# Splitting five weight sections on GpSimd instead of ScalarE and VectorE, in a four-layer graph network

## Chip, cores and metric

One Trainium2 chip, all 8 cores, each with 8 of the 64 graphs and the whole set of weights. There is no communication between cores. The metric is the device time of the slowest core in microseconds (us); lower is better.

## What is computed

Four graph layers in a row, each followed by a residual and a layer norm without weights. Cut to what matters:

```python
x = _layernorm(x + _L0(x, adj, ...))   # three hops: relu(x W0 + T x W1 + T T x W2 + b), T from exp(leaky_relu(.)) * adj
x = _layernorm(x + _L1(x, adj, ...))   # 8 heads: Xp = x Wp + bp; relu(tanh(adj * (Xp C) Xp^T) Xp)
x = _layernorm(x + _L2(x, adj, ...))   # qk = x Wqk; w = softmax(sum(scores * adj)); w * (x Wv)
x = _layernorm(x + _L3(x, adj, ...))   # three GCN layers: adj (x W1) + b1, relu, W2, relu, W3 + b3
```

x is 64 x 128 x 256 and adj 64 x 128 x 128, both float32.

## The kernel before

A core works on four lanes (l0 to l3) of two graphs each; a lane has its own tiles in SBUF and two PSUM banks. Every engine's program is a list of calls written out by hand (`a_...` for the first two layers, `b_...` and `c_...` for the third and fourth, `norm_...` for the layer norms), and the engines meet through semaphores alone, so the order on an engine is the order in the code. The transfers into SBUF that matter here are all issued by SyncE (SP), one after the other.

The products with weights are made to float32 precision out of three matmuls in the shorter format fp32r: high times low, low times high and high times high (`product`, L350 to L352). So each weight has to be split once: `w_hi` is `w_raw` rounded to fp32r, `w_lo` is `w_raw - w_hi`. The weights lie side by side in `w_raw`, in eight sections: 0 to 2 for the first layer, 3 for the second (512 columns), 4 for the third (768 columns), 5, 6 and 7 for the fourth (512 each). Before the change `split_weights(n)` on ScalarE makes `w_hi` (L855) as soon as the section's transfer has landed, and `lo_of_weights(n)` on VectorE makes `w_lo` (L1075) after it. Both are calls in the lists; TensorE waits for both in `has_weights(n)`, ahead of the first product with that section. Activations are split in the same way (`xa_hi` and `xa_lo`, L1146, and others).

GpSimd does little: at the start it fills constants, then `split_bias` makes the high and low part of some bias rows (a copy, L1435, of 128x512 and a subtraction, L1439, of 32x512), and from then on it only makes the reciprocal root of a layer norm, `norm_scale(n, t)` (a power, L1429, of 128x2), for norm n of lane t. VectorE gives it the variance (`norm_eps`, L1107) and takes the result in `norm_rows` (L1114), whose output TensorE transposes (`a_x1t`, `b_x2t`, L373).

Other names that come up: `a_z` adds the two attention terms and makes the leaky relu, `zrelu` (L1166, from SBUF alone); `a_exp` is ScalarE's exponential; `a_alpha` multiplies it with adj (L1173, from SBUF alone); `a_rsum` sums its rows on TensorE (L436); `a_rrec` (L1180), `a_rt` (L444) and `a_trans` (L1185) normalise; `a_scores` is TensorE's score product (L515) and, on VectorE, its product with adj (L1195); `a_tanh`, `a_xht`, `a_xp` and `a_xpt` belong to the second layer (`a_xp` on TensorE is L499).

Of the kernel before, what the change touches and what calls it, by code (L numbers as in the profile page):

```python
# [16 lines left out]
F32 = mybir.dt.float32  # L17
F32R = mybir.dt.float32r
ALU = mybir.AluOpType
# [139 lines left out]
def build(nc, x, xT, aT, wraw, wvT, bk, cT, out):  # L159
    with ExitStack() as ctx:  # L160
        def sb(name, shape, dt=F32):
            return ctx.enter_context(nc.sbuf_tensor(name, shape, dt))

        def sem(name):
            return ctx.enter_context(nc.semaphore(name))


        w_raw = sb("w_raw", [P, W_END])
        w_hi = sb("w_hi", [P, W_END], F32R)
        w_lo = sb("w_lo", [P, W_END], F32R)  # L170
# [23 lines left out]
        w_loaded = [None, None] + [sem(f"w{n}_loaded") for n in range(2, 8)]  # L194
        w_hi_ready = [sem(f"w{n}_hi_ready") for n in range(8)]
        w_lo_ready = [sem(f"w{n}_lo_ready") for n in range(8)]
# [11 lines left out]
        bias_ready = sem("bias_ready")  # L208
# [74 lines left out]
        sections = list(zip(edges, edges[1:]))  # L283
# [547 lines left out]
        def _(act):  # L831
# [8 lines left out]
            def split_weights(n, part=None):  # L840
                a, b = sections[n]
                high, raw = w_hi[:, a:b], w_raw[:, a:b]
                if n > 1:

                    act.wait_ge(w_loaded[n], 16)
                elif part < C:

                    act.wait_ge(chunk_loaded[n][part], 16)
                    a += part * (Y2W if n else D)
                    high, raw = w_hi[:, a:a + D], w_raw[:, a:a + D]  # L850
                else:

                    act.wait_ge(wva_sb, 1)
                    high, raw = (w.rearrange("p (c w) -> p c w", c=C)[:, :, D:Y2W] for w in (high, raw))
                act.activation(high, raw, copy).then_inc(w_hi_ready[n], 1)  # L855
# [21 lines left out]
            def a_y2(t):  # L877

                act.wait_ge(y2_mm, t.at(G))
                act.activation(t.y2, t.side[:, :, 0:Y2W], copy).then_inc(y2_ready, 1)  # L880
# [9 lines left out]
            def a_x1_hi(t):  # L890
                evacuate(t.x1_hi, 1, x1t_mm, x1_hi_ready, t)

            def a_xpt(t):

                act.wait_ge(xpt_mm, t.at(1))
                for m in range(C):
                    op = act.activation(t.xp_t[:, m], t.half(0, m), ident_f, bias=bp_c[:, m:m + 1])
                op.then_inc(xpt_ready, 1)
# [4 lines left out]
            def a_xht(t):  # L903
                evacuate(t.xh_t, 1, xht_mm, xht_ready, t)
# [10 lines left out]
            def b_x2_hi(t):  # L915
                evacuate(t.x2_hi, 1, x2t_mm, x2_hi_ready, t)
# [57 lines left out]
            xa_hi(l3)  # L974
            a_exp(l1)
            a_y2(l2)
            split_weights(3)
            split_weights(4)
            a_y2(l3)
            a_zed(l0)  # L980
            a_exp(l2)
# [3 lines left out]
            a_x1_hi(l0)  # L985
            a_zed(l3)
            a_xpt(l0)
            split_weights(6)
            a_x1_hi(l1)
            a_xct(l0)  # L990
            a_xp(l0)
            a_xpt(l1)
            split_weights(5)
            a_x1_hi(l2)
            a_xp(l1)
            a_xct(l1)
# [13 lines left out]
            a_xp(l3)  # L1010
            a_xct(l3)
            b_x2_hi(l0)
            split_weights(7)
            a_xht(l2)
            a_tanh(l3, 0)
            b_qk(l0)
# [47 lines left out]
        def _(dve):  # L1064
            def lo_of_weights(n, part=None):
                a, b = sections[n]
                low, high, raw = w_lo[:, a:b], w_hi[:, a:b].bitcast(F32), w_raw[:, a:b]
                if part is not None and part < C:
                    one = slice(part * (b - a) // C, part * (b - a) // C + D)
                    low, high, raw = (w[:, one] for w in (low, high, raw))  # L1070
                elif part == C:
                    low, high, raw = (w.rearrange("p (c w) -> p c w", c=C)[:, :, D:Y2W] for w in (low, high, raw))

                dve.wait_ge(w_hi_ready[n], 1 if part is None else part + 1)
                dve.tensor_tensor(low, raw, high, ALU.subtract).then_inc(w_lo_ready[n], 1)  # L1075
# [27 lines left out]
            def norm_eps(n, t, graphs=range(G)):  # L1103
                part = slice(graphs[0], graphs[-1] + 1)

                dve.wait_ge(mv_ready[n], norm_step(n, t, graphs))
                dve.tensor_scalar(t.ve[n][:, part], t.mv[n][:, part, 1], EPS, None, ALU.add).then_inc(ve_ready[n], 1)  # L1107
# [10 lines left out]
            def a_sum(n, t):  # L1118

                mm, x_in = ((h_mm, t.xa), (xh_mm, t.x1))[n]  # L1120
                if n == 0:

                    dve.wait_ge(x_loaded[t.n], 16)

                dve.wait_ge(mm, t.at(1))
                dve.scalar_tensor_tensor(t.ya, t.bank(0).rearrange("p (b d) -> p b d", b=G), 0.0, x_in,
                                         ALU.max, ALU.add).then_inc(y_ready[n], 1)
# [54 lines left out]
            def a_trans(t):  # L1182

                dve.wait_ge(rt_mm, t.at(1))
                dve.tensor_tensor(t.trans, t.alpha, t.side[:, 0, 0:G * P].rearrange("p (b n) -> p b n", b=G),  # L1185
                                  ALU.mult).then_inc(trans_ready, 1)

            def a_x1_lo(t):
                lo_part(t.x1_lo, t.x1_hi, 1, x1_hi_ready, x1_lo_ready, t)
# [9 lines left out]
            def b_x2_lo(t):  # L1199
                lo_part(t.x2_lo, t.x2_hi, 1, x2_hi_ready, x2_lo_ready, t)  # L1200
# [9 lines left out]
            def c_wmin(t):  # L1210

                dve.wait_ge(wt_mm, t.at(1))
                dve.tensor_reduce(t.wmin[:], t.ps[:, :, D:D + P], AX_X, ALU.min).then_inc(wmin_ready, 1)
# [61 lines left out]
            norm_aggr(0, l0)  # L1275
            a_rrec(l2)
            norm_eps(0, l0)
            lo_of_weights(3)
            a_trans(l2)
            norm_rows(0, l0)  # L1280
            a_rrec(l3)
# [8 lines left out]
            norm_eps(0, l1)  # L1290
            norm_rows(0, l1)
            a_x1_lo(l1)
            lo_of_weights(6)
            a_sum(0, l3)
            norm_eps(0, l2)
            lo_of_weights(4)
            norm_rows(0, l2)
            norm_stats(0, l3)
            a_scores(l0, 0)
# [6 lines left out]
            a_x1_lo(l3)  # L1306
            a_scores(l1, 1)
            a_scores(l2, 0)
            lo_of_weights(5)
            a_sum(1, l0)  # L1310
            norm_stats(1, l0)
            norm_aggr(1, l0)
# [16 lines left out]
            c_wsum(l0)  # L1329
            b_x2_lo(l1)  # L1330
            c_wmin(l0)
            lo_of_weights(7)
            b_x2_lo(l2)
            c_wnorm(l0)
            c_weigh(l0)
# [87 lines left out]
        @block.gpsimd  # L1423
        def _(pool):
            def norm_scale(n, t, graphs=range(G)):
                part = slice(graphs[0], graphs[-1] + 1)

                pool.wait_ge(ve_ready[n], t.at(G, graphs[-1] + 1) if n == 3 else t.at(1))
                pool.tensor_tensor(t.rs[n][:, part], t.ve[n][:, part], neg_half[:, part], ALU.pow)\  # L1429
                    .then_inc(rs_ready[n], 1)  # L1430

            def split_bias():

                pool.wait_ge(bias_loaded, 16 * 2)
                pool.tensor_copy(bias_rows[:], bias_raw[:]).then_inc(bias_hi_ready, 1)  # L1435

                pool.wait_ge(bias_hi_ready, 1)
                low = slice(DH, 2 * DH)
                pool.tensor_tensor(bias_rows[low, :], bias_raw[low, :], bias_rows[low, :].bitcast(F32),  # L1439
                                   ALU.subtract).then_inc(bias_ready, 1)  # L1440

            def start():
                pool.memset(act_seed[:], 0.0).then_inc(seed_ready, 1)
                pool.memset(ident[:], 0.0).then_inc(consts, 1)
                pool.memset(ones[:], 1.0).then_inc(consts, 1)
                pool.memset(neg_half[:], -0.5).then_inc(consts, 1)
                pool.memset(bias_raw[:], 0.0).then_inc(bias_zeroed, 1)

                pool.wait_ge(consts, 3)
                pool.affine_select(out=ident[:], in_=ident[:], compare_op=ALU.not_equal, fill=1.0, base=0,  # L1450
                                   pattern=[[-1, P]], channel_multiplier=1).then_inc(ident_ready, 1)
                pool.tensor_copy(ones_r[:], ones[:]).then_inc(consts, 1)
                pool.memset(c_t[:], 0.0).then_inc(c_zeroed, 1)

            start()
            split_bias()
            norm_scale(0, l0)
            norm_scale(0, l1)
            norm_scale(0, l2)
            norm_scale(0, l3)  # L1460
            norm_scale(1, l0)
            norm_scale(1, l1)
            norm_scale(1, l2)
            norm_scale(2, l0)
            norm_scale(1, l3)
            norm_scale(2, l1)
            norm_scale(2, l2)
            norm_scale(2, l3)
            norm_scale(3, l0, [0])
            norm_scale(3, l0, [1])  # L1470
            norm_scale(3, l1, [0])
            norm_scale(3, l1, [1])
            norm_scale(3, l2, [0])
            norm_scale(3, l2, [1])
            norm_scale(3, l3, [0])
            norm_scale(3, l3, [1])
# [49 lines left out]
```

## Time and profile before

| | before |
|---|---|
| time, median of 3 runs | 119.56 us (118.38 to 119.88) |
| the profiled execution | 118.45 us; its span on the slowest core, 3, 116.7 us |
| spans of the 8 cores | 116.0 to 116.7 us |
| TensorE busy | 108.0 us (93%) |
| VectorE busy | 83.5 us (72%) |
| ScalarE busy | 63.0 us (54%) |
| GpSimd busy | 18.1 us (15%), 34 instructions |
| transfers | all input has landed by about 24 us |

The span goes from the first to the last instruction; the time has 1.75 us more around it. Busy shares are means over stages with different limits, so what a change is worth is read from the stage where it acts. A start is when the engine took the instruction up: one that is held by another engine inside its execution shows that as a longer duration, not as a wait.

### The profile page before, as it was taken

To read this page: it belongs to the slowest core of one execution; us is meant where nothing else is said; L and a number is where in the kernel's file an instruction comes from. 1 tells how busy PE (TensorE), PEld (TensorE's weight loads), DVE (VectorE), ACT (ScalarE), POOL (GpSimd) and SP (SyncE) were. 2 spreads that over 40 slices of the span, in tenths; PEclk is the share of its full clock that TensorE was granted. 3 is DMA by queue.
4 is the path that set the end of the run, shared out by engine and by line. 5 is a ranking of instruction groups with operands and counts; after the bars stand their busy time and mean duration, and the time that the engine had idled before them with its cause. 6 is when DMAs were issued, how large, how long until landed. Compare 5 with 4: busy or idle time off the path is not lost.

```text
span 116.7 us, 2478 instructions; the slowest of 8 cores (116.0 to 116.7 us)
## 1 busy us (share of the span) xinstructions
PE 108.0 (93%) x944; PEld 99.7 (85%) x944; DVE 83.5 (72%) x252; ACT 63.0 (54%) x142; POOL 18.1 (15%) x34
## 2 busy tenths in 40 slices
PE   5989999999999999999999999999989999999900
PEld 5989989999999997978987868989979999999700
DVE  0415895068866479944999999988989972479990
ACT  2715640733043557596958377138759687967200
POOL 6000700000302040200022020220130100014260
PEclk9999999999999999999999999999999999999996
DMA  2998999500000000000000000000000000002204
GB/s 73 208 263 249 336 268 191 189 0 3 0 0 6 0 0 8 0 0 6 0 0 0 6 0 0 0 0 6 3 0 0 0 6 0 0 0 87 93 15 164
DMA packets 5462, 6.35 MB, mean 54 GB/s; under 512 B 838, under 2 KB 4166, under 8 KB 5452
## 3 DMA queue, kind: packets, MB, share of 16 engines
q1 hardware_dynamic: 5020, 5.68, 16.8%
q10 hardware_dynamic: 432, 0.53, 2.0%
q8 instruction: 7, 0.11, 0.4%
q14 instruction: 3, 0.02, 0.1%
HBM read 5.16 MB, written 1.05 MB: 53 GB/s over the span
## 4 chain that ended last, share of the span: by engine, by line
PE 45%; DVE 28%; DMA 7%; ACT 5%; POOL 5%; issue 4%; SPq 2%; POOLq 1%; DVEq 0%
DMA w_raw<-in_wraw 7%; PE ps L350 5%; DVE space L1114 5%; PE ps L352 5%; PE ps L351 5%; POOL rs L1429 5%; DVE st L1091 4%; PE ps L380 4%; DVE space L1195 4%; PE ps L515 3%; PE ps L451 3%; PE ps L473 2%; DVE space L1244 2%; DVE space L1226 2%; PE ps L373 2%
## 5 line engine op out<-in xcount | busy, mean ns | idle before, releaser
L1429 POOL TENSOR_TENSOR rs<-ve,neg_half 128x2 f32<-128x2 f32 (+1 forms) x20 | 14.0, 701 | 85.4 <-DVE ve L1107 85.4
L350 PE MATMUL ps<-w_hi,split 128*128 128x256 f32 (+2 forms) x64 | 20.5, 320 | 0.0
L351 PE MATMUL ps<-w_lo,split 128*128 128x256 f32 (+2 forms) x64 | 18.9, 295 | 0.0
L352 PE MATMUL ps<-w_hi,split 128*128 128x256 f32 (+2 forms) x64 | 18.8, 294 | 0.0
L860 ACT ACTIVATE space<-ps 128x512 f32<-128x512 f32 x20 | 11.7, 596 | 11.8 <-PE ps L451 7.7
L1114 DVE TENSOR_SCALAR space<-space,mv,rs 128x256 f32<-128x256 f32 x32 | 11.9, 407 | 2.8 <-POOL rs L1429 2.5
L1091 DVE BATCH_NORM_STATS2 st<-space 128x6 f32<-128x256 f32 x32 | 12.4, 418 | 0.3
L350 PEld LDWEIGHTS ps<-w_hi,split 128*128 128x128 f32 x64 | 12.2, 191 | 0.3 <-issue 0.2
L351 PEld LDWEIGHTS ps<-w_lo,split 128*128 128x128 f32 x64 | 12.1, 190 | 0.2
L352 PEld LDWEIGHTS ps<-w_hi,split 128*128 128x128 f32 x64 | 12.1, 189 | 0.0
L1195 DVE TENSOR_TENSOR space<-ps,space 128x1024 f32<-128x1024 f32 x8 | 9.6, 1217 | 2.9 <-PE ps L515 2.9
L913 ACT ACTIVATE space<-space 128x1024 f32<-128x1024 f32 x8 | 8.4, 1056 | 3.9 <-DVE space L1195 3.8
L1080 DVE TENSOR_TENSOR split<-ps,split 128x512 fp32r<-128x512 f32 x12 | 8.2, 686 | 2.9 <-ACT split L860 2.9
L350 PE MATMUL ps<-split,w_lo 128*128 128x256 f32 x32 | 9.8, 307 | 0.1
L860 ACT ACTIVATE split<-ps 128x512 fp32r<-128x512 f32 x12 | 7.2, 598 | 3.6 <-PE ps L373 2.1
L380 PE MATMUL ps<-space 128*128 128x128 f32 x64 | 8.7, 279 | 0.4 <-ACT space L860 0.3
L352 PE MATMUL ps<-split,w_hi 128*128 128x256 f32 x32 | 9.0, 281 | 0.0
L351 PE MATMUL ps<-split,w_hi 128*128 128x256 f32 x32 | 9.0, 281 | 0.0
L1075 DVE TENSOR_TENSOR w_lo<-w_raw,w_hi 128x512 fp32r<-128x512 f32 (+3 forms) x11 | 6.5, 593 | 3.1 <-ACT w_hi L855 3.1
L515 PEld LDWEIGHTS ps<-space 32*128 32x128 f32 x128 | 7.3, 186 | 1.4 <-issue 0.8
L1238 DVE TENSOR_TENSOR split<-space,split 128x512 fp32r<-128x512 f32 x8 | 5.5, 687 | 4.2 <-ACT split L940 3.4
L515 PE MATMUL ps<-space 32*128 32x128 f32 x128 | 8.5, 283 | 0.0
(95 smaller groups left out, 241.6 us busy)
## 6 DMA issues: line engine op xcount, KB each, us to landing
w_raw<-in_wraw SPq DMA_DIRECT2D x5, 256.0 KB, 7.3
space<-in_x SPq DMA_DIRECT2D x4, 256.0 KB, 6.1
out<-space SPq DMA_DIRECT2D x8, 128.0 KB, 1.9
space<-in_xT SPq DMA_DIRECT2D x3, 256.0 KB, 7.5
space<-in_aT SPq DMA_DIRECT2D x4, 128.0 KB, 7.1
w_raw<-in_wraw SPq DMA_DIRECT2D x1, 384.0 KB, 7.0
wv_cols<-in_wvT ACTq DMA_DIRECT2D x1, 262.5 KB, 6.5
w_raw<-in_wraw ACTq DMA_DIRECT2D x2, 128.0 KB, 3.6
```

Of the source, the lines that this page charges most:

```text
L350: pe.matmul(dst, left[1], right[0], start=start, stop=False, skip_group_check=True)
L351: pe.matmul(dst, left[0], right[1], start=False, stop=False, skip_group_check=True)
L352: return pe.matmul(dst, left[0], right[0], start=False, stop=stop, skip_group_check=True)
L380: mm = pe.matmul(t.quarter(bank, c * G + b), rows[:, b, c * P:(c + 1) * P], t.adj[:, b, :], start=True, stop=True)
L515: mm = pe.matmul(t.quarter(q % 2, c * G + b), t.xp_t[rows_q, c, b, :], t.xc_t[rows_q, c, b, :], start=True, stop=True)
L860: act.activation(dst, t.bank(bank), copy).then_inc(ready, 1)
L913: act.activation(t.attn[:, q], t.attn[:, q], ACT.Tanh).then_inc(attn_ready, 1)
L1080: dve.tensor_tensor(dst, t.bank(bank), hi.bitcast(F32), ALU.subtract).then_inc(ready, 1)
L1091: op = dve.bn_stats(t.st[n][:, b, :], y[:, b, :])
L1114: op = dve.tensor_scalar(dst[:, b, :], y[:, b, :], t.mv[n][:, b, 0:1], t.rs[n][:, b:b + 1], ALU.subtract, ALU.mult)
L1195: dve.tensor_tensor(t.attn[:, 2 * k:2 * k + 2].rearrange("p q c b n -> p (q c) (b n)"), t.ps.rearrange("p q (c m) -> p (q c) m", c=C), adj ...
L1429: pool.tensor_tensor(t.rs[n][:, part], t.ve[n][:, part], neg_half[:, part], ALU.pow)\
```

## The change

GpSimd makes both parts of sections 3 to 7. The five calls of `split_weights` leave ScalarE's list, the five of `lo_of_weights` leave VectorE's, and GpSimd's list gets ten calls: sections 3, 4 and 5 behind `split_bias`, sections 6 and 7 between `norm_scale(0, l1)` and `norm_scale(0, l2)`. Nothing else is moved; sections 0 to 2 stay where they were. The new functions, cut from the diff:

```diff
@@ gpsimd
+            def hi_of_weights(n):
+                a, b = sections[n]
+                pool.wait_ge(bias_ready, 1)
+                pool.wait_ge(w_loaded[n], 16)
+                pool.tensor_copy(w_hi[:, a:b], w_raw[:, a:b]).then_inc(w_hi_ready[n], 1)
+
+            def lo_of_weights(n):
+                a, b = sections[n]
+                pool.wait_ge(w_hi_ready[n], 1)
+                pool.tensor_tensor(w_lo[:, a:b], w_raw[:, a:b], w_hi[:, a:b].bitcast(F32), ALU.subtract)\
+                    .then_inc(w_lo_ready[n], 1)
...
             split_bias()
+            hi_of_weights(3)
+            lo_of_weights(3)
+            hi_of_weights(4)
+            lo_of_weights(4)
+            hi_of_weights(5)
+            lo_of_weights(5)
             norm_scale(0, l0)
             norm_scale(0, l1)
+            hi_of_weights(6)
+            lo_of_weights(6)
+            hi_of_weights(7)
+            lo_of_weights(7)
             norm_scale(0, l2)
```

and of the lists on ScalarE and VectorE, of five removals each:

```diff
@@ scalar
             a_y2(l2)
-            split_weights(3)
-            split_weights(4)
             a_y2(l3)
...
@@ vector
             a_x1_lo(l1)
-            lo_of_weights(6)
             a_sum(0, l3)
             norm_eps(0, l2)
-            lo_of_weights(4)
             norm_rows(0, l2)
```

GpSimd's program from the bias rows to the first layer norms, before the change (`rs_0` to `rs_3` are the results of `norm_scale(0, ...)` for l0 to l3):

```order
L1435 CAST bias_rows<-bias_raw 128x512
L1439 TENSOR_TENSOR bias_rows<-bias_raw,bias_rows 32x512
L1429 TENSOR_TENSOR rs_0<-ve_0,neg_half 128x2
L1429 TENSOR_TENSOR rs_1<-ve_1,neg_half 128x2
L1429 TENSOR_TENSOR rs_2<-ve_2,neg_half 128x2
```

and the same place now:

```order
L1439 CAST bias_rows<-bias_raw 128x512
L1443 TENSOR_TENSOR bias_rows<-bias_raw,bias_rows 32x512
L1427 CAST w_hi<-w_raw 128x512
L1433 TENSOR_TENSOR w_lo<-w_raw,w_hi 128x512
L1427 CAST w_hi<-w_raw 128x768
L1433 TENSOR_TENSOR w_lo<-w_raw,w_hi 128x768
L1427 CAST w_hi<-w_raw 128x512
L1433 TENSOR_TENSOR w_lo<-w_raw,w_hi 128x512
L1419 TENSOR_TENSOR rs_0<-ve_0,neg_half 128x2
L1419 TENSOR_TENSOR rs_1<-ve_1,neg_half 128x2
```

Six instructions now stand ahead of `rs_0`; four more (sections 6 and 7) follow behind `rs_1`, ahead of `rs_2`.

VectorE's program around the first layer norm of l2, before the change (`ve_2` is what `norm_scale(0, l2)` reads, `st_3` the statistics of l3):

```order
L1080 TENSOR_TENSOR split_1<-ps,split_1 128x512
L1075 TENSOR_TENSOR w_lo<-w_raw,w_hi 128x512
L1126 SCALAR_TENSOR_TENSOR space<-ps,space 128x512
L1107 TENSOR_SCALAR ve_2<-mv_2 128x2
L1075 TENSOR_TENSOR w_lo<-w_raw,w_hi 128x768
L1114 TENSOR_SCALAR space<-space,mv_2,rs_2 128x256 x2
L1091 BN_STATS st_3<-space 128x6 x2
L1195 TENSOR_TENSOR space<-ps,space 128x1024
```

and now:

```order
L1075 TENSOR_TENSOR split_1<-ps,split_1 128x512
L1121 SCALAR_TENSOR_TENSOR space<-ps,space 128x512
L1102 TENSOR_SCALAR ve_2<-mv_2 128x2
L1109 TENSOR_SCALAR space<-space,mv_2,rs_2 128x256 x2
L1086 BN_STATS st_3<-space 128x6 x2
L1190 TENSOR_TENSOR space<-ps,space 128x1024
```

The two subtractions for sections 6 and 4 are gone, one ahead of `ve_2` and one behind it; the rest stands in the same order.

## Rows read from the trace of the kernel before

**Rows 1.** Busy time by stretch, core 3 (columns: stretch, length, each engine's busy us).

```profile
core 3: us, PE busy (x) PEld busy (x) DVE busy (x) ACT busy (x) POOL busy (x), PEclk, DMA share, GB/s
24.00:36.00 12.00, 12.00 (x83) 11.09 (x82) 9.50 (x29) 2.52 (x5) 1.09 (x1) 1.00 0.00 1
```

**Rows 2.** Spans and granted TensorE clock, of two cores.

```profile
core 3: 116.7 us, clock 0.992
core 4: 116.3 us, clock 0.997
```

**Rows 3.** Timeline of GpSimd, core 3: start, duration, instruction, wait before it.

```profile
11.80 0.61 POOL L1435 CAST bias_rows<-bias_raw 128x512 fp32r<-128x512 f32 x1 [9.37 <-DMA bias_raw<-in_bk]
12.50 1.61 POOL L1439 TENSOR_TENSOR bias_rows<-bias_raw,bias_rows 32x512 fp32r<-32x512 f32 x1
...
37.21 0.70 POOL L1429 TENSOR_TENSOR rs<-ve,neg_half 128x2 f32<-128x2 f32 x1 [6.89 <-DVE ve L1107]
42.26 1.33 POOL L1429 TENSOR_TENSOR rs<-ve,neg_half 128x2 f32<-128x2 f32 x1 [4.34 <-DVE ve L1107]
```

**Rows 4.** Timeline of VectorE, core 3.

```profile
11.97 0.99 DVE L1075 TENSOR_TENSOR w_lo<-w_raw,w_hi 128x512 fp32r<-128x512 f32 x1 [0.73 <-ACT w_hi L855]
12.88 1.24 DVE L1153 SCALAR_TENSOR_TENSOR z_const<-z_bias,wv_cols 128x1 f32<-128x1 f32 x1
...
15.94 0.42 DVE L1173 TENSOR_TENSOR space<-space 128x256 f32<-128x256 f32 x1
16.28 0.68 DVE L1146 TENSOR_TENSOR split<-space,split 128x512 fp32r<-128x512 f32 x1
16.88 0.42 DVE L1173 TENSOR_TENSOR space<-space 128x256 f32<-128x256 f32 x1
...
24.84 0.42 DVE L1166 SCALAR_TENSOR_TENSOR space<-space 128x256 f32<-128x256 f32 x1
...
26.11 0.42 DVE L1173 TENSOR_TENSOR space<-space 128x256 f32<-128x256 f32 x1
...
37.95 0.73 DVE L1114 TENSOR_SCALAR space<-space,mv,rs 128x256 f32<-128x256 f32 x2 [0.82 <-POOL rs L1429]
...
40.82 0.68 DVE L1075 TENSOR_TENSOR w_lo<-w_raw,w_hi 128x512 fp32r<-128x512 f32 x1
...
44.94 1.21 DVE L1195 TENSOR_TENSOR space<-ps,space 128x1024 f32<-128x1024 f32 x1
```

**Rows 5.** Timeline of GpSimd, core 0.

```profile
13.59 1.28 POOL L1439 TENSOR_TENSOR bias_rows<-bias_raw,bias_rows 32x512 fp32r<-32x512 f32 x1
```

**Rows 6.** Timeline of TensorE, core 3.

```profile
17.91 0.50 PE L436 MATMUL ps<-ones,space 128*128 128x1 f32 x4
...
26.78 0.50 PE L436 MATMUL ps<-ones,space 128*128 128x1 f32 x4
...
43.07 1.16 PE L515 MATMUL ps<-space 32*128 32x128 f32 x16
...
51.55 0.66 PE L499 MATMUL ps<-ident,space 128*128 128x128 f32 x4
```

**Rows 7.** Timeline of SyncE's transfer issues, core 3 (section 3, then 4 to 7).

```profile
9.04 0.76 SPq L311 DMA_DIRECT2D w_raw<-in_wraw  x1
14.24 2.02 SPq L311 DMA_DIRECT2D w_raw<-in_wraw  x4
```

**Rows 8.** Transfers of sections 3 and 4, core 3: size, us from issue to landing.

```profile
w_raw<-in_wraw SPq DMA_DIRECT2D x1, 256.0 KB, 6.9
w_raw<-in_wraw SPq DMA_DIRECT2D x1, 384.0 KB, 7.0
```

**Rows 9.** Timeline of SyncE's transfer issues, core 4 (sections 4 to 7).

```profile
14.35 1.90 SPq L311 DMA_DIRECT2D w_raw<-in_wraw  x4
```

**Rows 10.** Transfers of sections 3 and 4, core 4.

```profile
w_raw<-in_wraw SPq DMA_DIRECT2D x1, 256.0 KB, 6.7
w_raw<-in_wraw SPq DMA_DIRECT2D x1, 384.0 KB, 7.3
```

**Rows 11.** Timeline of VectorE, core 4.

```profile
24.46 0.42 DVE L1166 SCALAR_TENSOR_TENSOR space<-space 128x256 f32<-128x256 f32 x1
```

More of the change, by code:

```diff
@@ L987, in _ @@
             a_xpt(l0)
-            split_weights(6)
             a_x1_hi(l1)
@@ L992, in _ @@
             a_xpt(l1)
-            split_weights(5)
             a_x1_hi(l2)
@@ L1012, in _ @@
             b_x2_hi(l0)
-            split_weights(7)
             a_xht(l2)
@@ L1277, in _ @@
             norm_eps(0, l0)
-            lo_of_weights(3)
             a_trans(l2)
@@ L1308, in _ @@
             a_scores(l2, 0)
-            lo_of_weights(5)
             a_sum(1, l0)
@@ L1331, in _ @@
             c_wmin(l0)
-            lo_of_weights(7)
             b_x2_lo(l2)
```

## Prediction

> **What bounds the kernel now.** I read the busy times by stretch first, then the chain that ended last, then the rows of each engine where the change acts. TensorE is the bound of the first third: from 24 to 36 us it is busy for 12.00 of 12 us while VectorE has 9.50, ScalarE 2.52 and GpSimd 1.09 [rows 1]. Later TensorE still fills most of the time, but the chain leaves it for a piece that runs x1_lo(l1), w_lo of section 6 (40.82), a_sum(0, l3), then GpSimd's `rs` for l2 (42.26), norm_rows(0, l2) and a_scores (44.94) [rows 3, 4]. So VectorE work that is taken away can count around 41 us, and VectorE work that is made late before 30 us costs, because TensorE has no slack to give there. The slowest core is 3 with 116.7 us, core 4 has 116.3 [rows 2].
>
> **What is removed.** Five `w_hi` copies from ScalarE and five `w_lo` subtractions from VectorE. A 512-wide subtraction takes 0.68 us (that of section 6 at 40.82) [rows 4], so five, one of them half as wide again, are about 3.7 us of VectorE; most of it lies where VectorE waits anyway. ScalarE is not on the chain where its copies stand; I count nothing for them, and up to 0.2 us if one holds up an evacuation.
>
> **What is added, and its price.** Ten GpSimd instructions. The copy has a row of its own shape: 128x512 took 0.61 us [rows 3]. The subtraction has none on 128 partitions; the nearest are 32x512, 1.28 us undisturbed on core 0 [rows 5] and 1.61 on core 3 [rows 3]. Bounds: 1.15 us from below (what was left of the 1.61 after VectorE's instruction ended, next part), and four times that, 4.6 us, from above, if the time went with partitions. I take 1.28, since the copy of all 128 partitions needs no more than 0.61 for the same 512 columns. The Trainium skill speaks against the change here: GPSIMD Engine Reference, section Elementwise — side-by-side cycle accounting, has the two-input operation on GpSimd at 4497 ns for 2048 columns, about twice VectorE's. An estimate from it is 1.12 us for 512; by it the sum would be the same to 0.2 us, and the 4.6 would be out.
> For the 768-wide section 4 I scale by columns: copy 0.83, subtraction 1.86. From one GpSimd instruction to the next pass 0.09 us (12.41 to 12.50) [rows 3].
>
> **The hidden cost: the two engines shut each other out.** On core 3 VectorE's subtraction of section 2 starts at 11.97, during GpSimd's copy (11.80 to 12.41), and takes 0.99 instead of 0.68 us. GpSimd's subtraction is issued at 12.50, and ends 1.15 us after that VectorE instruction does (12.96 to 14.11). z_const, one column wide, is issued at 12.88 and ends at 14.12, with it [rows 3, 4]. So a VectorE instruction whose two tensor inputs both lie in SBUF waits for the whole GpSimd instruction, the reverse holds as well, and who asks first is served first. I take those with one input in PSUM to be free of it. Where the new GpSimd work meets such VectorE instructions is therefore the question, and it starts when a section lands.
>
> *Section 3.* It is issued at 9.04 and lands 6.9 us later, at 15.94 [rows 7, 8]. Here VectorE has three such instructions in a row: a_alpha(l0) at 15.94, xa_lo(l2) at 16.28, a_alpha(l1) at 16.88 [rows 4]. In turn: alpha(l0) until 16.36, the copy until 16.84 (0.48 after it), xa_lo(l2) until 17.39, GpSimd's subtraction until 18.54 (1.15 after), alpha(l1) until 18.83 (0.29 after, 256 columns). Before, it ended at 17.30 and TensorE's a_rsum(l1) began at 17.91 [rows 6]; now it can begin at 18.88. Loss **0.97 us**, and TensorE, which then works without a pause up to 36 us [rows 1], can't make it up. Behind alpha(l1) on VectorE wait a_rrec(l0) and a_trans(l0); their readers on TensorE stand after a_rsum(l1), so they cost nothing more. With a landing half a microsecond later, the copy comes behind xa_lo(l2) or alpha(l1) and the loss is none.
>
> *Sections 4 and 5.* Section 4 is issued at 14.24 and lands 7.0 us later, at 21.24 [rows 7, 8]. Copy, subtraction, copy of 5, with gaps: its subtraction of 5 runs from 24.86 to 26.14. Before, zrelu(l2) starts at 24.84, alpha(l2) ends at 26.53 [rows 4] and a_rsum(l2) starts at 26.78 [rows 6], so there are 0.2 us of slack. On core 3, already late by 0.97, zrelu(l2) comes at 25.81, waits until 26.14 and ends at 26.43 instead of 26.24: the slack takes that. On core 4 section 3 lands 6.7 us after issue, so it meets the same three instructions (its VectorE runs 0.4 us ahead of core 3's; by the same steps the loss is 0.94), but section 4 is issued at 14.35 and lands 7.3 us later, at 21.65 [rows 9, 10], and GpSimd holds on until 26.5; zrelu(l2), at 24.46 before [rows 11] and 25.40 now, ends 0.95 late and costs 0.75 more: **1.69 us** there. A core that escapes the first meeting has zrelu(l2) at its old time, in the middle of the last subtraction, and loses 0.4 to 0.8.
>
> *Sections 6 and 7* are queued behind norm_scale(0, l1), which runs from 37.21 to 37.91 [rows 3]: four instructions until 42.04. norm_scale(0, l2) waits behind them. Before, it was issued at 42.26 and took 1.33 us, for VectorE's 768-wide w_lo kept it out [rows 3]; now it runs from 42.1 to 42.8 instead of ending at 43.59. VectorE's norm_eps(0, l2) comes 0.6 earlier (w_lo of 6 is gone), which would allow 41.7, so GpSimd's queue takes 0.4 us of what could be had; but the next step is bound by TensorE, which hides them (without that cover they would come off the gain): the scores of l0 run from 43.07 to 44.23 [rows 6], and a_scores(l0, 0), which started at 44.94 [rows 4], can start at about 44.28. It gains 0.66 us. Through tanh, a_xht and the evacuation this reaches TensorE's a_xp(l2), which waited at 51.55 [rows 6], with about 0.65. w_lo of 5 and w_hi of 7 let another short stall go; I add 0.15. Gain **0.8 us**, on every core. The readers of the new pieces are safe by order: has_weights(3) stands behind a_x1t(l0), which needs norm_scale(0, l0), and that is queued behind section 5 on GpSimd; has_weights(4) to (7) stand behind b_x2t(l0), which needs norm_scale(1, l0), queued behind section 7.
>
> **Sum.** Core 3: 116.7 + 0.97 - 0.8 = 116.9. Core 4: 116.3 + 1.69 - 0.8 = 117.2, now the slowest: +0.5 us. The profiled execution took 118.45 us for its span of 116.7, so 118.95 by it; the median of the runs shown is 119.56, 1.1 us above it, and 120.05 by that. I take the middle of both, rounded down a little as landings vary: 119.4 us. No change that a measurement would tell.
>
> **Rivals.**
> *The meetings are missed (faster).* If section 3 lands after about 16.4 on the slow cores, or GpSimd releases early, only the gain is left: -0.8 us, 117.65 on the profiled execution, 118.8 on the median. For it: the landing is within half a microsecond of escaping. Against: sections 4 and 5 then meet zrelu(l2). Chance 0.15.
> *Two full meetings on the slowest core (slower).* If core 3, too, gets core 4's landings, or alpha(l0) is caught as well, the loss is 1.7 to 2.6 and the net +0.9 to +1.8: 120.5 to 121.4 on the median. It decides as soon as section 4 lands later than 21.5 on a core whose section 3 landed before 16.2. Chance 0.17.
> *GpSimd's subtraction goes with partitions (slower by much).* At 4.6 us each, the four instructions of sections 6 and 7 alone take 10.8 us after 37.91, so norm_scale(0, l2) starts at 48.7 instead of 42.26 [rows 3]: 6 us late on the chain, 124 us or more. Against it stands the copy of 0.61. Chance 0.03.
> *norm_rows contends too.* When norm_rows(0, l1) at 37.95 shuts out the copy of 6 for 0.7 us, norm_scale(0, l2) ends at 43.4 and the gain shrinks from 0.8 to 0.3 us: 119.9. Its two instructions take 0.73 us together, 0.37 each, and alpha, of as many columns, 0.42 [rows 4]: it reads its one input hardly faster than alpha reads each of two, which speaks against a second port. The Trainium skill's SBUF — State Buffer, section Who interferes with whom, lists tensor_scalar among those that can take a mode that uses the shared ports. By that rule it would; the row shows no such mode. Chance 0.03.
>
> **How the numbers follow.** The forecast (meetings and gain about even) has 0.60, the rivals 0.15, 0.17, 0.03 and 0.03, and 0.02 is left over. The range runs from the fast rival on the profiled execution, 117.7, to the double meeting on the median, 120.8. About 2% is what a measurement of this kernel can tell: faster by that needs 2.4 us, three times the whole gain (0.04); slower by that needs the double meeting at its worst or the partition rival (0.08); 0.88 for no difference.
>
> **What would show it.** Right: GpSimd's 128x512 subtraction at 1.15 to 1.3 us undisturbed; on some cores alpha(l1) or zrelu(l2) stretched to over 1 us with TensorE idle just after, at a_rsum; a_scores(l0, 0) no longer behind 0.7 us of VectorE; norm_scale(0, l2) at 0.7 us. Wrong: VectorE's times unchanged between 16 and 27 us, subtractions of several us, or a gain well over 1 us after 40 us.

## The result, and the profile after

The changed kernel is slower by a little: 1.013 times the time before, with a 95% interval of 1.006 to 1.019. (The ratios here and below leave out executions in which one die of the chip took longer than the other at a lower clock, and those more than 1.5% above the fastest of their kernel; the ones of after that are left go from 120.1 to 121.4 us.) The profiled execution took 120.28 us against 118.45, its slowest core is again 3, and every core is longer, by 0.8 to 1.7 us. Core 3 has 118.4 us, core 4 117.1, for 116.7 and 116.3 [rows 2]. The head of the page after:

```profile
span 118.4 us, 2483 instructions; the slowest of 8 cores (117.1 to 118.4 us)
PE 108.3 (91%) x944; PEld 100.2 (85%) x944; DVE 82.5 (70%) x247; ACT 60.4 (51%) x137; POOL 27.3 (23%) x44
```

GpSimd gained 9.2 us of work, VectorE lost only 1.0 us of busy time although five subtractions (about 3.7 us) left it: the instructions that stayed have become longer. The busy times by stretch on core 3 say where it hurt (the first line of the fence names the columns). TensorE, which was busy for all 12 us from 24 to 36 [rows 1], now has 10.50, and 7.08 of the 8 us behind that:

```profile
core 3: us, PE busy (x) PEld busy (x) DVE busy (x) ACT busy (x) POOL busy (x), PEclk, DMA share, GB/s
24.00:36.00 12.00, 10.50 (x76) 9.54 (x75) 9.42 (x25) 2.52 (x5) 4.70 (x4) 1.00 0.01 3
36.00:44.00 8.00, 7.08 (x47) 6.40 (x46) 5.44 (x15) 2.04 (x4) 4.42 (x5) 1.00 0.00 0
```

TensorE's timeline (start, duration, instruction, the wait before it) has just one wait in each of these stretches. The first row is a_rsum(l2), which began at 26.78 before [rows 6]; the second is a_x1t(l1), the transposes behind norm_rows(0, l1):

```profile
28.40 0.61 PE L436 MATMUL ps<-ones,space 128*128 128x1 f32 x4 [1.50 <-DVE space L1168]
41.60 0.66 PE L373 MATMUL ps<-ident,space 128*128 128x128 f32 x4 [0.92 <-DVE space L1109]
```

Before the change a_x1t(l1) began without a wait:

```profile
38.95 0.60 PE L373 MATMUL ps<-ident,space 128*128 128x128 f32 x4
```

The line numbers have moved: 1168 is alpha, 1161 zrelu, 1109 norm_rows, 1419 `rs`, 1427 and 1433 the new pieces of the weights. GpSimd's timeline of core 3, which answers to [rows 3], and VectorE's, which answers to [rows 4]:

```profile
16.68 0.68 POOL L1427 CAST w_hi<-w_raw 128x512 fp32r<-128x512 f32 x1 [2.30 <-DMA w_raw<-in_wraw]
17.44 1.33 POOL L1433 TENSOR_TENSOR w_lo<-w_raw,w_hi 128x512 fp32r<-128x512 f32 x1
23.07 0.83 POOL L1427 CAST w_hi<-w_raw 128x768 fp32r<-128x768 f32 x1 [4.30 <-DMA w_raw<-in_wraw]
23.98 1.82 POOL L1433 TENSOR_TENSOR w_lo<-w_raw,w_hi 128x768 fp32r<-128x768 f32 x1
25.75 0.81 POOL L1427 CAST w_hi<-w_raw 128x512 fp32r<-128x512 f32 x1
26.63 1.43 POOL L1433 TENSOR_TENSOR w_lo<-w_raw,w_hi 128x512 fp32r<-128x512 f32 x1
...
38.79 0.70 POOL L1419 TENSOR_TENSOR rs<-ve,neg_half 128x2 f32<-128x2 f32 x1 [7.32 <-DVE ve L1102]
39.44 0.61 POOL L1427 CAST w_hi<-w_raw 128x512 fp32r<-128x512 f32 x1
40.13 1.27 POOL L1433 TENSOR_TENSOR w_lo<-w_raw,w_hi 128x512 fp32r<-128x512 f32 x1
...
44.37 0.69 POOL L1419 TENSOR_TENSOR rs<-ve,neg_half 128x2 f32<-128x2 f32 x1 [1.01 <-DVE ve L1102]
```

```profile
16.80 0.83 DVE L1168 TENSOR_TENSOR space<-space 128x256 f32<-128x256 f32 x1
...
24.81 1.28 DVE L1161 SCALAR_TENSOR_TENSOR space<-space 128x256 f32<-128x256 f32 x1
...
26.86 1.82 DVE L1168 TENSOR_TENSOR space<-space 128x256 f32<-128x256 f32 x2
...
39.52 0.67 DVE L1109 TENSOR_SCALAR space<-space,mv,rs 128x256 f32<-128x256 f32 x1 [0.81 <-POOL rs L1419]
40.12 1.43 DVE L1109 TENSOR_SCALAR space<-space,mv,rs 128x256 f32<-128x256 f32 x1
...
45.09 0.74 DVE L1109 TENSOR_SCALAR space<-space,mv,rs 128x256 f32<-128x256 f32 x2 [0.80 <-POOL rs L1419]
```

Two places, read one beside the other. At 24 us: zrelu(l2) is taken up at 24.81, in the middle of section 4's subtraction (23.98 to 25.80), and ends at 26.09, 0.29 us after it; the two alphas from 26.86 then meet section 5's subtraction, and a_rsum(l2) waits for the first of them. At 39 us: `rs` ends at 39.49, and GpSimd goes on with its copy of section 6 at 39.44 on the record, while norm_rows, which needs that `rs` by a semaphore, starts at 39.52, 0.08 us behind the copy. Its two instructions take 0.67 and 1.43 us where they took 0.73 together [rows 4]: the first ends at 40.19, 0.14 us behind the copy, and the second at 41.55, 0.15 behind the subtraction. The one at 45.09, which no GpSimd work meets, has 0.74 again.

To put sizes to it on all cores I took the start of the same TensorE instruction in both traces (944 in each, in the same order) and subtracted. From 17.8 us on, the difference moves in four stretches and little in the rest:

| step of TensorE's start, after minus before, us | over the 8 cores | core 3 | core 4 |
|---|---|---|---|
| ahead of a_rsum(l1) (at 17.8) | -0.22 to 0.55 | -0.06 | 0.24 |
| from a_rsum(l1) to a_rsum(l2), section 3 | -0.02 to 0.35 | 0.02 | 0.00 |
| at a_rsum(l2), sections 4 and 5 | 0.45 to 1.62 | 1.62 | 0.57 |
| at a_x1t(l1), sections 6 and 7 | 1.13 to 1.14 | 1.13 | 1.13 |
| from there to 70 us | -0.84 to -0.87 | -0.85 | -0.87 |
| rest | -0.30 to 0.06 | -0.15 | -0.24 |
| span | 0.83 to 1.71 | 1.71 | 0.83 |

The steps of the first three rows differ from core to core; the one of sections 6 and 7 is the same on all, and the prediction has nothing in its place.

### The profile page after: what moved, and what is told of

It reads as the page before. It is cut to its first block, busy times and chain, and to the rows that moved or that the text cites. A ratio compares the mean times of both kernels' runs of the same rounds, so it can differ in the third digit from the quotient of the medians.

```text
span 118.4 us, 2483 instructions; the slowest of 8 cores (117.1 to 118.4 us)
## 1 busy us (share of the span) xinstructions
PE 108.3 (91%) x944; PEld 100.2 (85%) x944; DVE 82.5 (70%) x247; ACT 60.4 (51%) x137; POOL 27.3 (23%) x44
## 3 DMA queue, kind: packets, MB, share of 16 engines
HBM read 5.16 MB, written 1.05 MB: 52 GB/s over the span
## 4 chain that ended last, share of the span: by engine, by line
PE 52%; DVE 27%; issue 11%; POOL 5%; ACT 2%; POOLq 1%; DVEq 0%
PE ps L350 6%; PE ps L352 6%; PE ps L351 6%; DVE space L1109 6%; PE ps L633 5%; DVE st L1086 5%; PE ps L515 5%; POOL rs L1419 4%; PE ps L380 4%; PE ps L491 3%; DVE space L1239 2%; DVE space L1221 2%; PE ps L373 2%; DVE space L1121 2%; DVE space L1190 2%
## 5 line engine op out<-in xcount | busy, mean ns | idle before, releaser
L1419 POOL TENSOR_TENSOR rs<-ve,neg_half 128x2 f32<-128x2 f32 (+1 forms) x20 | 13.0, 650 | 70.5 <-DVE ve L1102 70.5
L350 PE MATMUL ps<-w_hi,split 128*128 128x256 f32 (+2 forms) x64 | 20.7, 324 | 0.0
L352 PE MATMUL ps<-w_hi,split 128*128 128x256 f32 (+2 forms) x64 | 19.1, 299 | 0.0
L1109 DVE TENSOR_SCALAR space<-space,mv,rs 128x256 f32<-128x256 f32 x32 | 13.2, 447 | 2.8 <-POOL rs L1419 2.4
L380 PEld LDWEIGHTS ps<-space 128*128 128x128 f32 x64 | 7.8, 191 | 0.7 <-ACT space L860 0.4
```

The source lines that it names most:

```text
L350: pe.matmul(dst, left[1], right[0], start=start, stop=False, skip_group_check=True)
L352: return pe.matmul(dst, left[0], right[0], start=False, stop=stop, skip_group_check=True)
L380: mm = pe.matmul(t.quarter(bank, c * G + b), rows[:, b, c * P:(c + 1) * P], t.adj[:, b, :], start=True, stop=True)
L1109: op = dve.tensor_scalar(dst[:, b, :], y[:, b, :], t.mv[n][:, b, 0:1], t.rs[n][:, b:b + 1], ALU.subtract, ALU.mult)
```

## The experiments

**Which VectorE instructions GpSimd shuts out.** The theory after the trace: norm_rows has but one tensor input, yet takes what GpSimd needs, as the two-input operations do. Its rival: an instruction with one tensor input runs freely, and norm_rows was long for another reason of that place. A kernel of its own runs each form of VectorE instruction alone and at the start of a long GpSimd instruction (it computes nothing of the reference):

```
if c == "bysub":
    pool.tensor_tensor(psub[:], a4, b4, ALU.subtract)
elif c == "bycopy":
    pool.tensor_copy(pcopy[:], a4)
elif c == "byset":
    pool.memset(pset[:], 0.0)
```

> A kernel of its own, without the graph layers: VectorE runs ten forms of instruction on 128x256 (and 128x512 alone), each started while GpSimd is inside a 128x1024 subtraction (about 2.4 us), a copy (about 1.0 us), a memset, or nothing. Theory A (tensor_scalar on SBUF is shut out as an instruction with two SBUF inputs is, whatever its speed): tensor_scalar and the SBUF copy take 0.4 us alone and over 1.5 us against the subtraction; forms with an input in PSUM and bn_stats stay at 0.4 in all columns. Theory B (only the two pointer scalars, read from SBUF, make it wait): the tensor_scalar with plain numbers and the copy stay at 0.4 us or less against the subtraction, those with pointers take over 1.5. Theory C (any VectorE instruction that reads SBUF waits): bn_stats and the forms with one PSUM input stretch as well. If 512 columns take less than 0.25 us more than 256, the form reads two columns a cycle; with 0.27 more, one.

Groups by line and shape of core 5 (busy us, then mean ns of one): the tile's name says what stood beside it, `wide` is alone with 512 columns; 209 and 215 are tensor_scalar with pointers and with numbers, 218 is a copy, 221 subtracts two SBUF operands, 227 is line 209 reading PSUM:

```profile
L209 DVE TENSOR_SCALAR alone<-xs,pair 128x256 f32<-128x256 f32 x1 | 0.2, 231 | 0.0
L209 DVE TENSOR_SCALAR bysub<-xs,pair 128x256 f32<-128x256 f32 x1 | 2.2, 2219 | 0.0
L209 DVE TENSOR_SCALAR bycopy<-xs,pair 128x256 f32<-128x256 f32 x1 | 0.8, 816 | 0.0
L209 DVE TENSOR_SCALAR byset<-xs,pair 128x256 f32<-128x256 f32 x1 | 0.7, 724 | 0.0
L209 DVE TENSOR_SCALAR wide<-xs,pair 128x512 f32<-128x512 f32 x1 | 0.4, 365 | 0.0
L215 DVE TENSOR_SCALAR bysub<-xs 128x256 f32<-128x256 f32 x1 | 2.1, 2140 | 0.0
L218 DVE COPY bysub<-xs 128x256 f32<-128x256 f32 x1 | 2.1, 2140 | 0.0
L221 DVE TENSOR_TENSOR alone<-xs 128x256 f32<-128x256 f32 x1 | 0.4, 361 | 0.0
L221 DVE TENSOR_TENSOR bysub<-xs 128x256 f32<-128x256 f32 x1 | 2.3, 2270 | 0.0
L221 DVE TENSOR_TENSOR bycopy<-xs 128x256 f32<-128x256 f32 x1 | 0.9, 948 | 0.0
L221 DVE TENSOR_TENSOR byset<-xs 128x256 f32<-128x256 f32 x1 | 0.4, 360 | 0.0
L221 DVE TENSOR_TENSOR wide<-xs 128x512 f32<-128x512 f32 x1 | 0.6, 628 | 0.0
L227 DVE TENSOR_SCALAR bysub<-ps,pair 128x256 f32<-128x256 f32 x1 | 0.4, 364 | 0.0
L233 DVE BATCH_NORM_STATS2 bysub<-xs 128x6 f32<-128x256 f32 x1 | 0.4, 370 | 0.0
```

tensor_scalar from SBUF to SBUF waits through GpSimd's subtraction (2219 ns for 231), its copy (816) and its memset (724); the two-input subtraction waits through the first two (2270 and 948 for 361), not the memset. What reads PSUM (364) and the statistics (370) go on beside GpSimd. With plain numbers in place of the pointers, and as a copy, the one-input form waits just as long (2140), so the pointers are not the reason. So the rival falls. The Trainium skill, SBUF — State Buffer, section Who interferes with whom, has tensor_scalar and copies contending with GpSimd where they take a mode that uses both ports, two SBUF inputs contending with a GpSimd instruction that reads, and the engine that issues first keeping the ports for its whole instruction. These rows agree, for the case that they show: in all of them GpSimd issued first.

**Why the rows of before hid it.** The prediction argued that norm_rows, at 0.37 us for 256 columns, reads hardly faster than alpha at 0.42. A second kernel of its own times tensor_scalar at two widths in five settings:

```
WIDTHS = (256, 512)
def from_idle(n):
    return dve.tensor_scalar(alone[:, 0:n], a[:, 0:n], pair[:, 0:1], pair[:, 1:2], ALU.subtract, ALU.mult)
def tt_from_idle(n):
    return dve.tensor_tensor(alone[:, 0:n], a[:, 0:n], b[:, 0:n], ALU.subtract)
```

> A kernel of its own: VectorE's tensor_scalar with two pointer scalars on 256 and 512 columns, GpSimd idle, in five settings (behind a memset, from idle, back to back, pointers in two tensors, source and destination in one tensor), and a subtraction from idle. Open is why norm_rows takes 0.41 us for 256 columns in the graph kernel and 0.23 alone in the probe before. Theory A (it always reads two columns a cycle, and 0.41 is fixed time that the probe's memset hid): in every setting 512 columns take 0.13 us more than 256, and from idle 256 take about 0.4. Theory B (in some settings it falls to one column a cycle): there 512 take 0.27 us more.

VectorE's timeline of core 2 (start, duration, instruction, wait before it): behind a memset, from idle, and the two-input subtraction from idle:

```profile
11.41 0.23 DVE L215 TENSOR_SCALAR alone<-xs,pair 128x256 f32<-128x256 f32 x1
12.56 0.36 DVE L215 TENSOR_SCALAR alone<-xs,pair 128x512 f32<-128x512 f32 x1
13.58 0.41 DVE L218 TENSOR_SCALAR alone<-xs,pair 128x256 f32<-128x256 f32 x1 [0.65 <-POOL token L245]
14.65 0.55 DVE L218 TENSOR_SCALAR alone<-xs,pair 128x512 f32<-128x512 f32 x1 [0.66 <-POOL token L245]
23.43 0.43 DVE L232 TENSOR_TENSOR alone<-xs 128x256 f32<-128x256 f32 x1 [0.65 <-POOL token L245]
24.51 0.69 DVE L232 TENSOR_TENSOR alone<-xs 128x512 f32<-128x512 f32 x1 [0.65 <-POOL token L245]
```

Behind a memset, as in the first experiment, tensor_scalar takes 0.23 us for 256 columns, and not the 0.4 us that had been expected there; from idle it takes 0.41. At 256 columns from idle the two forms differ by 0.02 us; but 256 columns more cost tensor_scalar 0.13 to 0.14 us and the subtraction 0.26. The one does two columns in the time of the other's one, and most of 0.41 us is time that does not depend on the columns (0.41 - 0.14 = 0.27). That, and not one port, is why one width told nothing. The Trainium skill's VectorE: DVE Perf Modes, section Mode 2×_2P, says that a tensor_scalar from SBUF to SBUF streams the halves of one tensor through both read ports; the slope of 0.13 us against 0.26 agrees.

**Sections 6 and 7 behind the last norm_rows, 3 to 5 as changed.**

```
@@ GpSimd's program @@
             norm_scale(0, l1)
+            norm_scale(0, l2)
+            norm_scale(0, l3)
+            pool.wait_ge(x_ready[0], 4)
             hi_of_weights(6)
...
             lo_of_weights(7)
-            norm_scale(0, l2)
-            norm_scale(0, l3)
```

> Changed kernel, with sections 6 and 7 behind norm_scale(0, l3) on GpSimd, after a wait for norm_rows(0, l3). Theory 1 (norm_rows(0, l1) is shut out by section 6's copy and subtraction, which makes a_x1t(l1) 1.05 us late on every core): a_x1t(l1) waits no longer, the gain of 0.8 us behind it stays, a time of 1.0 us under the changed kernel, ratio to before 1.000 to 1.008. Rival (VectorE's forms with one PSUM input are shut out too): a_scores and the lo parts between 47 and 53 us are stretched instead, and the ratio stays at 1.010 or more.

On core 3 norm_rows(0, l1) is back at its old duration, and a_x1t(l1) has no wait before it (VectorE, then TensorE):

```profile
38.16 0.74 DVE L1109 TENSOR_SCALAR space<-space,mv,rs 128x256 f32<-128x256 f32 x2 [0.82 <-POOL rs L1419]
```

```profile
39.16 0.60 PE L373 MATMUL ps<-ident,space 128*128 128x128 f32 x4
```

The step at a_x1t(l1) is 0.00 (within 0.01) on all eight cores, and the gain behind it is still 0.85 to 0.87. The ratio is 1.004 (0.997 to 1.011): the loss can't be told from nothing any more, though this interval still overlaps that of the changed kernel, so it is the trace that parts the two. This run also caught the first meeting of the prediction, on core 6, where section 3 landed at about 15.7. VectorE there:

```profile
15.86 1.10 DVE L1141 TENSOR_TENSOR split<-space,split 128x512 fp32r<-128x512 f32 x1
16.88 1.49 DVE L1168 TENSOR_TENSOR space<-space 128x256 f32<-128x256 f32 x1
```

xa_lo(l2) waits for the copy, alpha(l1) for the subtraction and ends at 18.37, and a_rsum(l1) begins 1.02 us later than before. The prediction had 0.97.

**Sections 6 and 7 alone on GpSimd, and 3 to 5 alone.** Two kernels, each with the other sections given back to ScalarE and VectorE:

```
@@ only 6 and 7: GpSimd @@
-            hi_of_weights(3)
-            lo_of_weights(3)
...
-            lo_of_weights(5)
@@ only 6 and 7: ScalarE, then VectorE; 4 and 5 likewise @@
+            split_weights(3)
+            lo_of_weights(3)
@@ only 3 to 5: GpSimd @@
-            hi_of_weights(6)
-            lo_of_weights(6)
-            hi_of_weights(7)
-            lo_of_weights(7)
@@ only 3 to 5: ScalarE, then VectorE; 7 likewise @@
+            split_weights(6)
+            lo_of_weights(6)
```

> Changed kernel with sections 3, 4 and 5 back on ScalarE and VectorE: only 6 and 7 on GpSimd, where the changed kernel has them. Theory 1: no core is late at a_rsum(l1) or a_rsum(l2); every core is 1.0 us late at a_x1t(l1); behind it a gain of 0.3 to 0.6 us (w_lo of 6 and 7 gone, of 4 and 5 still there): ratio 1.002 to 1.008. Rival (sections 3 to 5 on GpSimd are what delays a_x1t(l1)): none late there, ratio under 1.

> Changed kernel, with sections 6 and 7 back on ScalarE and VectorE: only 3, 4 and 5 on GpSimd. Theory 1: the loss at a_rsum(l2) stays as in the changed kernel (0.5 to 1.7 us by core, by when section 4 lands), that at a_x1t(l1) is gone, and of the gain some 0.6 us is left (w_lo of 4 no longer holds norm_scale(0, l2)): ratio 1.000 to 1.008. Rival (the loss before 30 us is an accident of this execution's landings): no core is late at a_rsum(l2) by over 0.3 us, ratio 0.993 to 0.998.

With 6 and 7 alone, TensorE's steps of sections 3 to 5 are 0 (within 0.05) on every core, the one at a_x1t(l1) is 1.13 to 1.14 and the gain 0.60 to 0.64. VectorE and TensorE of core 3 show it as after does (here 1112 is norm_rows, both instructions in one row):

```profile
39.55 2.02 DVE L1112 TENSOR_SCALAR space<-space,mv,rs 128x256 f32<-128x256 f32 x2 [0.82 <-POOL rs L1425]
```

```profile
41.63 0.66 PE L373 MATMUL ps<-ident,space 128*128 128x128 f32 x4 [0.92 <-DVE space L1112]
```

With 3 to 5 alone, the step at a_x1t(l1) is 0.00 on every core, the one of sections 4 and 5 is 0.40 to 0.72 on six cores, and section 3 costs 1.00 on core 4 and more on core 7 (below). Both losses stand by themselves and add up. The gain does not add: 3 to 5 alone bring all of it, 0.84 to 0.87, where some 0.6 was expected. On core 3 either kernel, and after too, has the same first three steps: 0.26 us at the transposes behind norm_rows(0, l2) (44.42 in before), and 0.16 to 0.18 each at the two places at 50.34 and 51.55. In the kernel with 3 to 5 alone TensorE comes to those transposes (at 44.37) without a wait, so a second subtraction taken out of VectorE's way finds nothing more to win there. The times are less use: 1.005 (0.998 to 1.012) for 6 and 7, and 1.013 (1.004 to 1.022) for 3 to 5, in whose profiled execution core 7 was the slowest (118.6 us; the others 115.1 to 116.2) because it was 3.15 us late at 17.8 us. TensorE's clock made 1.60 of that: from 10 to 13 us that core has the granted clock (the figure ahead of the last two) at 0.69, where core 6 has 1.00. From 12 to 14 us it is 0.50, the lower of its two levels, 1.2 GHz:

```profile
10.00:13.00 3.00, 3.00 (x19) 2.85 (x18) 1.57 (x5) 1.34 (x3) 1.06 (x2) 0.69 1.00 319
```

Section 3 made most of the rest. On this late core, GpSimd's subtraction (17.33 to 18.65) met alpha(l0), on VectorE:

```profile
17.45 1.49 DVE L1170 TENSOR_TENSOR space<-space 128x256 f32<-128x256 f32 x1
```

a_rsum(l0) on TensorE waits for it and loses 1.46 us, and another 0.47 follows behind 17.8, so section 3 costs 1.93 here. Why the clock fell is not settled: TensorE had been busy for 2.37 of the 3 us from 5 to 8, but core 5 of before, with 2.29, kept 1.00. With a core that the clock made late, the 1.013 is no clean measure of this edit.

**All five sections where nothing meets them.** Section 3 waits for the second alpha, 4 and 5 for the first norm_rows, 6 and 7 for the last of its stage:

```
+            pool.wait_ge(alpha_ready, 2)
             hi_of_weights(3)
             lo_of_weights(3)
+            norm_scale(0, l0)
+            pool.wait_ge(x_ready[0], 1)
             hi_of_weights(4)
...
             lo_of_weights(5)
-            norm_scale(0, l0)
             norm_scale(0, l1)
+            norm_scale(0, l2)
+            norm_scale(0, l3)
+            pool.wait_ge(x_ready[0], 4)
             hi_of_weights(6)
...
             lo_of_weights(7)
-            norm_scale(0, l2)
-            norm_scale(0, l3)
```

> All five sections on GpSimd, each behind a wait that keeps it clear of the VectorE instructions it met: 3 behind a_alpha(l1), 4 and 5 behind norm_rows(0, l0), 6 and 7 behind norm_rows(0, l3). Theory 1 (the loss is nothing but the meetings): no loss at a_rsum(l2) and a_x1t(l1), the gain of 0.8 us stays: ratio 0.990 to 0.997. Rival (GpSimd's work costs wherever it stands, by slower reads of other engines): ratio 1.000 or more.

GpSimd of core 3 now has its copies and subtractions at their undisturbed durations, in stretches in which no zrelu, alpha or norm_rows runs (section 3 still holds xa_lo(l3) for 0.12 us, at no cost to TensorE):

```profile
17.57 0.61 POOL L1427 CAST w_hi<-w_raw 128x512 fp32r<-128x512 f32 x1 [3.65 <-DVE space L1168]
18.26 1.28 POOL L1433 TENSOR_TENSOR w_lo<-w_raw,w_hi 128x512 fp32r<-128x512 f32 x1
...
31.04 0.82 POOL L1427 CAST w_hi<-w_raw 128x768 fp32r<-128x768 f32 x1 [0.84 <-DVE space L1109]
31.95 1.82 POOL L1433 TENSOR_TENSOR w_lo<-w_raw,w_hi 128x768 fp32r<-128x768 f32 x1
```

All three losses are 0.00 (within 0.05) on all cores, the gain is 0.84 to 0.88, and the spans are shorter than before by 0.69 to 1.07 us; the profiled execution took 117.82 us. By time the ratio to before is 0.999 (0.993 to 1.005), where 0.990 to 0.997 was expected, and once more, in a second measurement of the same kernel:

> The version of e4_clear once more, since its interval (0.993 to 1.005) does not part a gain of 0.8 us from none. Theory 1: TensorE loses nothing up to 44 us and gains 0.75 to 0.85 us from there to 70, on all cores; ratio 0.990 to 0.997. Rival: 0.998 or more.

That gave 0.993 (0.985 to 1.001). Both intervals hold 1: the trace of the first measurement shows the gain of 0.8 us on every core, the times can't tell this version from before. From the changed kernel they tell it, since 1.005 and 1.001 at the upper ends lie below 1.006.

**One wait, with the order kept.** The smallest edit that could undo the step at a_x1t(l1): GpSimd starts section 6 only when norm_rows(0, l1) has ended.

```
             norm_scale(0, l1)
+            pool.wait_ge(x_ready[0], 2)
             hi_of_weights(6)
```

> Changed kernel with one more wait on GpSimd: section 6 starts when norm_rows(0, l1) is done, in the same place. Theory 1 (the copy and the subtraction shut norm_rows out): a_x1t(l1) is no longer late by 1.0 us; GpSimd's four instructions end 0.75 us later, norm_scale(0, l2) is now late behind them, and of the gain of 0.8 us only 0.2 to 0.4 is left; with the loss at a_rsum(l2) a ratio of 1.004 to 1.012. Rival (what makes a_x1t(l1) late is something else that the place brings): it stays 1.0 us late.

The step is 0.00 on all cores, but the gain shrinks to 0.36 to 0.40. GpSimd of core 3:

```profile
39.85 0.61 POOL L1427 CAST w_hi<-w_raw 128x512 fp32r<-128x512 f32 x1 [0.84 <-DVE space L1109]
...
42.44 1.29 POOL L1433 TENSOR_TENSOR w_lo<-w_raw,w_hi 128x512 fp32r<-128x512 f32 x1
43.83 0.69 POOL L1419 TENSOR_TENSOR rs<-ve,neg_half 128x2 f32<-128x2 f32 x1
```

norm_scale(0, l2) has no idle time before it: it is held by the four instructions ahead of it in GpSimd's queue, which now begin later. In the changed kernel it waited for VectorE instead (1.01 us, above). So the wait saves the 1.13 at a_x1t(l1) and gives up about half of the gain (0.85 to 0.39 on core 3), and the place behind norm_scale(0, l3) is the better one. The ratio is 1.004 (0.997 to 1.011).

## Why the prediction was wrong

It said 119.4 us, a slowest core 0.5 us longer than before; the slowest core's span came out 1.71 us longer, and the profiled execution 1.83. Its rival of two full meetings had about this size, +0.9 to +1.8 us, but not the way: on core 3 section 3 cost 0.02, and 1.13 us of the loss came from sections 6 and 7, which that rival does not count. By its own steps:

- **Removed and added work: right.** GpSimd's 128x512 subtraction took 1.27 us (1.28 was taken from a 32-partition row), the copy 0.61, the 768-wide pair 0.83 and 1.82. The rival in which the time goes with the partitions is out. The estimate of 1.12 us, from the Trainium skill's GPSIMD Engine Reference, section Elementwise — side-by-side cycle accounting, is 0.15 low here.
- **The two engines shut each other out, first come first served: right**, and so is the freedom of what reads PSUM (364 ns beside a subtraction, in the first experiment). The rule as it was drawn from the rows of before, "a VectorE instruction whose two tensor inputs both lie in SBUF", was too narrow.
- **Section 3, 0.97 us on the cores where it lands early: right in size, missed in place.** Where it stopped a_rsum(l1) alone it cost 1.00 to 1.04 (core 6 above, core 4 of the kernel with 3 to 5, cores 3 and 7 of the one with a wait). In the profiled execution of after, section 3 landed later (at 16.6 on core 3, for 15.94 before), the copy only brushed alpha(l1) (0.83 us), and TensorE's step was 0.02. The prediction had said that half a microsecond would do that. A still later landing cost something too: on cores 0 and 6 GpSimd's subtraction held xa_lo(l3) (1.59 and 1.64 us), and TensorE lost 0.32 and 0.35 in that stretch. On cores made late by the clock it met zrelu or alpha(l0) as well: 1.93 on core 7 above, 0.88 on core 6 of the kernel with a wait.
- **Sections 4 and 5, 0 to 0.75 us behind a first meeting, 0.4 to 0.8 without one: right in kind, mis-sized on two cores.** No core of after had the first meeting in full. Six cores lost 0.45 to 0.83, cores 3 and 5 lost 1.62 and 1.55. On core 3 section 4 was there at about 23.0, not 21.24, so zrelu(l2) met the longer subtraction, and the alphas met section 5's as well, as no step had reckoned. In the three runs with this part unchanged and other landings it was -0.05 to 0.97, so 1.62 stands at the far end of a spread that landings make.
- **The loss from sections 6 and 7, counted at nothing: this is the step that failed.** norm_rows(0, l1) was held by GpSimd's copy and subtraction of section 6, and that cost 1.13 us on every core. The prediction did name the cause among its rivals, and gave it 0.03 because norm_rows "reads its one input hardly faster than alpha reads each of two, which speaks against a second port". A single width can't show that, as the second experiment does. It also had the order the wrong way round: norm_rows was to come first and shut the copy out, for 0.5 us; in the trace the copy comes first, because GpSimd needs no signal to go from `rs` to the next instruction while VectorE does. The two instructions of norm_rows then wait for one GpSimd instruction each.
- **The gain of 0.8 us on every core: right**, 0.84 to 0.87. It is there in each kernel with all five sections moved, but for the one whose queue holds up norm_scale(0, l2). At a_xp(l2), where 0.65 was expected, the measured sum on core 3 is 0.64 in after and in the kernel kept clear. Whose work it was that stood in the way was only half seen: w_lo of section 6 was named for the 0.66, but taking away those of 3 to 5 does it as well.

With the steps measured, core 3 adds up as -0.06 + 0.02 + 1.62 + 1.13 - 0.85 - 0.15 = 1.71 us. Core 4, at 0.83, comes within 0.06 of the 0.89 that was worked out for it (0.94 + 0.75 - 0.8), by other terms: a sum that agrees proves none of its steps. Taking away the 1.13 alone brings the spans to between -1.05 and +0.57 us of before, in the kernel with 6 and 7 moved back.

## What to carry to other kernels

The price of work on GpSimd is less its own duration than the VectorE instructions that it meets: here every operation with two SBUF inputs, and every tensor_scalar or copy from SBUF to SBUF, waited for the whole of it. So look at what VectorE does next when GpSimd's queue runs on, above all straight behind a result that VectorE is waiting for, and put the long GpSimd work behind a wait that keeps it clear (here loss 0, gain 0.85 us in the trace). Whether an instruction shares something with the other engine is asked by running it beside that engine, not by its time at one width; its slope over two widths is a hint.

## What was not expected of the hardware

- A GpSimd memset, which reads nothing, holds up tensor_scalar (724 ns for 231), but not a subtraction of two SBUF operands (360 for 361).
- norm_rows(0, l1) was stretched by the same amount on all eight cores, 671 to 674 ns and 1429 to 1436 ns, though the cores' landings differ: the copy and norm_rows hang on the same `rs`, so they meet by the program's order and not by chance.
- In four of the profiled runs one core had a granted clock of 0.65 to 0.70 from 10 to 13 us, and of 0.50 from 12 to 14, as core 7 above, and lost 1.5 to 1.6 us between 10 and 13 us. TensorE had been busy there for 2.31 to 2.43 of the 3 us from 5 to 8. In one of the four, with 6 and 7 alone on GpSimd, no moved work had run by then.
